# Attention over 32 heads: the values of two key groups multiplied in one visit to TensorE's column tiles, with a fourth probability buffer

## The chip, the cores and the metric

The kernel runs on one core of a Trainium2 chip. The metric is the device time of one execution in microseconds (us); a lower time is better. The engines are called PE (TensorE; its weight loads stand in the profile as PEld), DVE (VectorE), ACT (ScalarE), POOL (GpSimd) and SP (SyncE, which here only issues transfers). PSUM is the memory that PE writes its products to and that DVE and ACT read.

## The reference

Two transformer layers run over x of 2 x 2048 x 256. The change lies in the first layer's attention:

```python
Q = jax.nn.relu(x @ Wq + bq); K = jax.nn.relu(x @ Wk + bk); V = jax.nn.relu(x @ Wv + bv)
scores = jnp.einsum('bqhd,bkhd->bhqk', Qh, Kh) / np.sqrt(dh)      # 16 heads of 16 columns, T = 2048
scores = jnp.where(key_mask[:, None, None, :] == 0, NEG, scores)
scores = jnp.where(tril[None, None, :, :] == 0, NEG, scores)      # causal
attn = jax.nn.softmax(scores, axis=-1) * query_mask[:, None, :, None]
out = jnp.einsum('bhqk,bkhd->bqhd', attn, Vh).reshape(B, T, U) + x
```

The feed-forward parts, the second layer's attention over landmarks and its mixture of experts are untouched.

## The kernel before, in words

The function `attention` works on the 2 x 16 heads in eight **quads** of four heads (`NQ = 8`, `HQ = 4`). The program is written out, without loops, and each engine runs its own list of the same steps, which `plan` makes.

The softmax is done in two sweeps over the scores. In the first sweep ("first" steps, line 872) PE multiplies a query tile of 128 rows with up to 512 keys into one of three PSUM buffers `pf` (`NF = 3`), and DVE takes the maximum over the keys (line 971 for a tile without the diagonal, line 968 for the one with it; the latter ends in a short read of an accumulator). 160 such steps per quad give every query its maximum, which then goes as extra rows into the query operand. In the second sweep ("score" steps, line 897) PE makes the scores again, turned (128 keys on the partitions, up to 512 queries in a row), less the maximum, in one of three buffers `pst` (`NS = 3`); where the tile holds the diagonal, a small multiplication (line 901) adds the causal mask; and ACT writes their exponentials to `prob` in SBUF (line 942).

The keys of a query block of 512 rows (`NB = 4` blocks) are cut into **groups**: a key tile of 128 each, and for the diagonal a group of 512 columns, one of 384 + 128 and one of 256. The four blocks have 3, 7, 11 and 15 groups, together 36 per quad. A "values" step (line 913) multiplies the values of a group with its probabilities, adding into the PSUM buffer `po`: four heads side by side, each on its own strip of 32 columns of PE's array (`tile_position=(0, HV * h)`), in f32. All four heads' multiplications of a group are issued together. Such a stretch of line 913, from the first of its matmuls to the next matmul of another line, is called a **visit** here. All other matmuls of the attention use the whole width of the array.

What sets the order is `plan`: for each group g come its four score steps; among them are strewn first steps of the *next* quad (steps 2 to 32 of a quad, so the last quad has none, and the first quad's own run ahead of all in a prologue); then the values of group g - 2 (`LAG = 2`). After the last group of a block DVE copies `po` out ("take", line 993), and one step later PE turns it (line 924) and DVE divides by the sum ("turn", lines 999 to 1005). The waits that matter are these: a first step waits until DVE has finished the one three before it (`max_ok`); a score step waits until ACT has finished the one three before it (`exp_ok`); a values step waits for its group's exponentials; and ACT, before it writes group g into its buffer of `prob`, waits for the values of the group that had the buffer (`NP = 3` buffers).

Of the kernel before, what the change touches and what calls it, by code (L numbers as in the profile page):

```python
# [647 lines left out]
def attention(nc, qs_dram, ks_dram, vs_dram, kbias_dram, mask_dram, att_dram, slots_dram, B, T, C, HEADS, HV, ctx):  # L648
# [13 lines left out]
    NB = T // QB  # L662
# [22 lines left out]
    NG, N1 = len(groups), len(first)  # L685
    ends = [i for i, f in enumerate(first) if f[2] + f[3] == (f[1] + 1) * P]
    last = [max(g for g in range(NG) if groups[g][0] == qb) for qb in range(NB)]

    LAG, NP = 2, 3
    assert NG % NP == 0
    FROM, TO = 2, NG - 3
    cost1 = [f[3] + 64 for f in first]
# [1 line left out]

    def plan(with_first):
        steps, done, spent, passed = [], 0, 0, 0
        for g in range(NG):
            for hh in range(HQ):  # L700
                steps.append(("score", g, hh))
                if with_first and FROM <= g < TO:
                    passed += width[g]
                    due = sum(cost1) * passed / (HQ * sum(width[FROM:TO]))
                    while done < N1 and spent + cost1[done] / 2 <= due:
                        steps.append(("first", done, 0))
                        spent += cost1[done]
                        done += 1
            if with_first and g == TO:
                steps.append(("max", 0, 0))  # L710
            if with_first and g == TO + 1:
                steps.append(("rows", 0, 0))
            if g >= LAG:
                steps.append(("values", g - LAG, 0))
                if g - LAG in last:
                    steps.append(("take", last.index(g - LAG), 0))
            if g >= LAG + 1 and g - LAG - 1 in last:
                steps.append(("turn", last.index(g - LAG - 1), 0))
        assert done == (N1 if with_first else 0)
        steps += [("values", g, 0) for g in range(NG - LAG, NG)] + [("take", NB - 1, 0), ("turn", NB - 1, 0)]  # L720
        return steps

    prologue = [("first", i, 0) for i in range(N1)] + [("max", 0, 0), ("rows", 0, 0)]
# [54 lines left out]
    def quads(eng, body):  # L778

        for n in range(NQ):  # L780
            body(n, n % 2, plan(n < NQ - 1), n // 2)
# [5 lines left out]
    with nc.Block() as block:  # L787

        @block.sync
        def _(sp):  # L790
# [32 lines left out]
            for n in range(NQ - 1):  # L823
                body(n, n % 2, plan(True))
# [1530 lines left out]
def two_layers(nc, x, Wq, bq, Wk, bk, Wv, bv, gamma, beta, Wr, br, W1, b1, W2, b2, w_qkv, w_proj, router_wT, e_bias,  # L2355
# [32 lines left out]
    with nc.cleanup_on_exit():  # L2388
        with ExitStack() as first:
            shared, load = first_weights(nc, w, C, Wr.shape[1], first)  # L2390
            with ExitStack() as c:
                norm_exact(nc, flat(x), xn, mask, kbias, load, B, N // P, C, c)
            with ExitStack() as c:
                project_and_ffn(nc, xn, w, shared, qs, ks, vs, ffn, B, T, C, HEADS, HV, c)
        with ExitStack() as c:
            attention(nc, rows(qs), rows(ks), vs, kbias, mask, att, slots, B, T, C, HEADS, HV, c)
# [79 lines left out]
```

How the kernel before makes its waits and increments, by code:

```python
    def __call__(self, ins):  # L34
        self.n += 1
        ins.then_inc(self.sem, 1)
        self.eng.wait_ge(self.sem, self.base + self.n)
# [2 lines left out]
def set_identity(nc, pool, ident, id0, id_ok):  # L40
    nc.gpsimd.memset(ident[:], 0.0).then_inc(id0, 1)
    pool.wait_ge(id0, 1)
    nc.gpsimd.affine_select(out=ident[:], in_=ident[:], compare_op=ALU.not_equal, fill=1.0, base=0,
                            pattern=[[-1, P]], channel_multiplier=1).then_inc(id_ok, 1)
# [16 lines left out]
    def join(self, lane):  # L61
        if self.last[lane]:
            self.eng.wait_ge(self.sem, self.base + self.last[lane])
# [16 lines left out]
def wait(eng, sem, value):  # L81
    if not (isinstance(value, int) and value <= 0):
        eng.wait_ge(sem, value)
# [122 lines left out]
        @block.sync  # L207
        def _(sp):
            for g in range(G):
                ts_ = slice(g * TG, g * TG + TG)
                sp.dma_start(x[:, ts_, :], xt[:, ts_, :]).then_inc(x_in[g], 16)
            load_ahead(sp)
            for g in range(G):
                ts_ = slice(g * TG, g * TG + TG)
                sp.wait_ge(xn_ok, g * TG + TG)
                sp.dma_start(xn_dram.rearrange("(t p) c -> p t c", p=P)[:, ts_, :], x[:, ts_, :]).then_inc(stored, 16)
            sp.wait_ge(mask_ok, 1)
            sp.dma_start(mask_dram, st[:, MASK, :]).then_inc(stored, 16)
            sp.wait_ge(kb_ok, 1)
            HB = kbias_dram.shape[0] // B
            TB = T // B
            for b in range(B):
# [903 lines left out]
            def take(n, u, s):  # L1126
                act.wait_ge(turn_ok, n + 1)
```

## Time and profile before

| | |
|---|---|
| median of 3 runs | 2600.82 us (2597.34 to 2602.14) |
| the profiled execution, its own time | 2597.53 us |
| its span, first to last instruction | 2595.7 us |
| PE busy over the span | 1996.6 us (77%) |
| DVE busy | 1641.4 us (63%) |
| ACT busy | 983.7 us (38%) |
| values matmuls (line 913), weight loads not counted | 2560 |

The span is the profiler's, and the time beside it is that of the same execution as the device counts it, 1.8 us longer. Busy shares are means over stages with different limits. The values matmuls are 1280 in the code; each f32 one stands twice in the trace. The ends of matmuls are modelled, starts are not.

### The profile page before, as it was taken

The numbers are of one execution on the slowest core, as the hardware profiler recorded it, in microseconds if no ns is written. First come the engines' busy times: TensorE is split into PE (matmuls) and PEld (weight loads), VectorE is DVE, ScalarE is ACT, GpSimd is POOL, SyncE is SP. The second block draws the span as 40 slices with busy tenths as digits, with TensorE's granted clock in tenths as the row PEclk, the third lists the DMA queues.
The fourth block names the chain that finished last, engine by engine and source line by source line (L and its number), as shares of the span: only waits on it lengthen the run. The fifth ranks groups of instructions, "written<-read, shape, count | busy, mean of one in ns | idle before, by whom it ended". The sixth has DMA issues, their size and how long they took to land. (4 is left out here: it accounts for less than half of the span.)

```text
span 2595.7 us, 34291 instructions
## 1 busy us (share of the span) xinstructions
PE 1996.6 (77%) x11806; PEld 1095.2 (42%) x11807; DVE 1641.4 (63%) x3948; ACT 983.7 (38%) x1830; POOL 487.3 (19%) x554
## 2 busy tenths in 40 slices
PE   0029996899999999999996088686308979899986
PEld 0016661233333333333332055454208956688843
DVE  8964448887878778787830994575004389444446
ACT  1113320266666666666676012253002345322200
POOL 1210003000000000000000330111760057466610
PEclk9999995699999999999998589898558989999998
DMA  2046656602020201202001642001220053455565
GB/s 79 33 124 209 202 187 223 221 1 75 1 75 1 75 15 61 69 7 75 1 10 38 206 157 78 1 1 66 107 99 1 1 183 100 130 168 167 186 250 187
DMA packets 170570, 251.13 MB, mean 97 GB/s; under 512 B 18946, under 2 KB 140674, under 8 KB 168738
## 3 DMA queue, kind: packets, MB, share of 16 engines
q1 hardware_dynamic: 137666, 171.20, 20.8%
q0 software_dynamic: 20064, 65.16, 6.8%
q10 hardware_dynamic: 12672, 12.58, 1.4%
q8 instruction: 98, 1.61, 0.3%
q14 instruction: 70, 0.57, 0.1%
HBM read 124.49 MB, written 124.01 MB: 96 GB/s over the span
## 5 line engine op out<-in xcount | busy, mean ns | idle before, releaser
L942 ACT ACTIVATE c_prob<-c_pst 128x512 f32<-128x512 f32 (+1 forms) x1152 | 585.9, 577 | 431.8 <-PE c_pst L897 225.0
L971 DVE TENSOR_REDUCE c_mx<-c_pf 128x1 f32<-128x512 f32 x768 | 498.9, 684 | 45.0 <-PE c_pf L872 43.1
L872 PE MATMUL c_pf<-c_ka,c_qa 97*128 97x512 bf16 (+3 forms) x1280 | 444.2, 375 | 59.8 <-DVE c_mx L971 25.2
L897 PE MATMUL c_pst<-c_qa,c_ka 100*128 100x512 bf16 (+3 forms) x1280 | 418.7, 352 | 15.2 <-ACT c_prob L942 5.4
L913 PE MATMUL c_po<-c_prob,c_vh 128*32 128x512 f32 (+3 forms) x2560 | 290.0, 539 | 0.0
L968 DVE CUSTOM_DVE_ANT_0 c_spare<-c_pf,c_cut 128x128 f32<-128x128 f32 (+3 forms) x512 | 240.9, 483 | 67.2 <-PE c_pf L872 66.7
L872 PEld LDWEIGHTS c_pf<-c_ka,c_qa 97*128 97x128 bf16 x1280 | 124.2, 98 | 305.2 <-DVE c_mx L971 166.2
L897 PEld LDWEIGHTS c_pst<-c_qa,c_ka 100*128 100x128 bf16 x1280 | 123.6, 98 | 285.8 <-ACT c_prob L942 208.3
L857 POOL DMA_DIRECT2D s_att<-c_att x8 | 4.3, 537 | 929.1 <-DVE c_att L1005 929.1
L1646 POOL DMA_INDIRECT s_parts<-x_yr,x_tags x144 | 139.8, 971 | 86.2 <-DVE x_yr L2316 62.9
L1852 DVE SCALAR_TENSOR_TENSOR i_X<-i_pm,i_eyes 128x512 f32<-128x512 f32 x48 | 32.6, 690 | 171.4 <-PE i_pm L1755 169.3
L2204 PE MATMUL x_ps<-x_gu,x_xs 128*128 x576 | 137.2, 381 | 0.0
L1646 POOL DMA_INDIRECT s_slots<-x_rows,place x128 | 125.4, 979 | 35.2 <-issue 34.1
L262 PE MATMUL ln_pk<-ln_ident,ln_st 128*32 128x128 f32 x1 | 0.4, 372 | 167.1 <-DVE ln_st L322 167.1
L2302 DVE TENSOR_TENSOR x_h<-x_ps,x_sg 128x256 f32<-128x256 f32 x72 | 30.6, 425 | 143.8 <-ACT x_sg L2273 90.9
L2204 PEld LDWEIGHTS x_ps<-x_gu,x_xs 128*128 128x128 f32 x576 | 104.7, 192 | 11.5
L901 PE MATMUL c_pst<-c_negk,c_idb 128*128 128x128 bf16 x512 | 99.3, 222 | 0.0
L993 DVE COPY c_osb<-c_po 128x512 f32<-128x512 f32 x32 | 21.9, 685 | 102.2 <-PE c_po L913 102.2
L913 PEld LDWEIGHTS c_po<-c_prob,c_vh 128*32 128x32 f32 x2560 | 54.9, 108 | 75.0 <-issue 48.4
L1755 PE MATMUL i_pm<-invT,i_B 128*128 128x128 f32 x192 | 31.0, 293 | 69.3 <-issue 69.3
L1171 PE MATMUL d_pT<-d_ident,qbd 128*128 128x128 f32 x64 | 13.0, 371 | 86.5 <-DVE qbd L1240 86.5
L2240 PE MATMUL x_ps<-x_xT,x_gu 128*128 128x512 f32 x128 | 63.0, 639 | 20.0 <-DMA x_xT<-s_turned 20.0
(338 smaller groups left out, 3249.1 us busy)
## 6 DMA issues: line engine op xcount, KB each, us to landing
s_slots<-c_zero POOLq DMA_DIRECT2D x6, 3264.0 KB, 12.6
x_xr<-s_slots SPq DMA_DIRECT2D x72, 272.0 KB
x_rows<-s_parts SPq DMA_DIRECT2D x8, 2048.0 KB, 9.1
c_qa<-s_qs SPq DMA_DIRECT2D x32, 384.0 KB
c_ka<-s_ks SPq DMA_DIRECT2D x32, 384.0 KB
s_vs<-b_va SPq DMA_DIRECT2D x32, 256.0 KB, 3.5
c_vh<-s_vs SPq DMA_DIRECT2D x8, 1024.0 KB, 13.7
s_qs<-b_parts SPq DMA_DIRECT2D x16, 384.0 KB, 3.1
```

Of the source, the lines that this page charges most:

```text
L872: nc.tensor.matmul(pf[:, i % NF, 0:kn], qa[0:R0, s, hh, qt * P:(qt + 1) * P], ka[0:R0, s, hh, k0:k0 + kn], start=True, stop=True).then_inc ...
L897: mm = nc.tensor.matmul(pst[:, u % NS, at:at + qn], ka[0:R1, s, hh, kt * P:(kt + 1) * P], qa[0:R1, s, hh, qb * QB + q0:qb * QB + q0 + qn], ...
L901: mm = nc.tensor.matmul(pst[:, u % NS, at:at + P], idb[:], negk[:], start=False, stop=True)
L913: mm = nc.tensor.matmul(po[HV * h:HV * h + HV, q0:q0 + qn], vh[:, s, kt, h, :], prob[:, a % NP, h, at:at + qn], start=(kt == 0), stop=(a i ...
L942: nc.scalar.activation(prob[:, g % NP, hh, 0:w], pst[:, u % NS, 0:w], ACT.Exp).then_inc(exp_ok, 1)
L968: nc.vector.tensor_tensor_reduce(spare[:, j % 2, 0:kn], pf[:, a % NF, 0:kn], cut[:, W1 - kn:], 1.0, 0.0, ALU.add, ALU.max, mx[:, fh, qt, p ...
L971: nc.vector.tensor_reduce(mx[:, fh, qt, part:part + 1], pf[:, a % NF, 0:kn], AX.X, ALU.max).then_inc(max_ok, 1)
L1646: return nc.gpsimd.indirect_dma_start(out=dst, out_offset=bass.IndirectOffsetOnAxis(ap=index.bitcast(U32), axis=0), in_=src, in_offset=None)
L1755: mm = nc.tensor.matmul(pm[:, (i % 2) * NG + g, k, :], lhs[:, n, :], rhs[:, n, :], start=True, stop=True)
L1852: nc.vector.scalar_tensor_tensor(dst[:, g * 4:g * 4 + 4, :], pm[:, (i % 2) * NG + g], -1.0, eyes[:, e:e + 1, :].to_broadcast([P, 4, P]), A ...
L2204: mm = nc.tensor.matmul(pgu[:, m % 2, i, :], xs[:, m % 2, i, k, :], gu[:, k, bass.ds(e, 1), :].rearrange("p o n -> p (o n)"), start=(k == ...
L2240: mm = nc.tensor.matmul(pg[:, q % 2, i, :], gu[:, k, E + e, i * I:(i + 1) * I], xT[:, c % 2, k, :], start=(k == 0), stop=(k == K - 1))
```

## The change

`plan` keeps the number of a group whose values are due in a list. When the list holds two groups, or when the kept group is its block's last, it writes out all their values steps one behind the other. `NP` grows to 4. Nothing else differs: the score, first, take and turn steps have their old order among themselves, and each values step keeps its waits.

```diff
-    LAG, NP = 2, 3
+    LAG, NP = 2, 4
...
         steps, done, spent, passed = [], 0, 0, 0
+        kept = []
...
             if g >= LAG:
-                steps.append(("values", g - LAG, 0))
+                kept.append(g - LAG)
+                if len(kept) == 2 or g - LAG in last:
+                    steps += [("values", v, 0) for v in kept]
+                    kept = []
                 if g - LAG in last:
                     steps.append(("take", last.index(g - LAG), 0))
...
-        steps += [("values", g, 0) for g in range(NG - LAG, NG)] + [("take", NB - 1, 0), ("turn", NB - 1, 0)]
+        kept += range(NG - LAG, NG)
+        steps += [("values", g, 0) for g in kept] + [("take", NB - 1, 0), ("turn", NB - 1, 0)]
```

In PE's list for a stretch of the third block of a quad with first steps, before (`c_pf` is a first step, `c_pst` a score step, `c_po` the values; "32x512 x4" are the four heads):

```order
L913 MATMUL c_po<-c_prob,c_vh 32x512 x4
L897 MATMUL c_pst<-c_qa,c_ka 128x512
L872 MATMUL c_pf<-c_ka,c_qa 128x512
L897 MATMUL c_pst<-c_qa,c_ka 128x512
L872 MATMUL c_pf<-c_ka,c_qa 128x128
L872 MATMUL c_pf<-c_ka,c_qa 128x512
L897 MATMUL c_pst<-c_qa,c_ka 128x512
L872 MATMUL c_pf<-c_ka,c_qa 128x512
L897 MATMUL c_pst<-c_qa,c_ka 128x512
L872 MATMUL c_pf<-c_ka,c_qa 128x512
L872 MATMUL c_pf<-c_ka,c_qa 128x256
L913 MATMUL c_po<-c_prob,c_vh 32x512 x4
```

The same stretch in the changed kernel (its lines stand five further down, 918 for 913, 902 for 897, 877 for 872):

```order
L902 MATMUL c_pst<-c_qa,c_ka 128x512
L877 MATMUL c_pf<-c_ka,c_qa 128x512
L902 MATMUL c_pst<-c_qa,c_ka 128x512
L877 MATMUL c_pf<-c_ka,c_qa 128x128
L877 MATMUL c_pf<-c_ka,c_qa 128x512
L902 MATMUL c_pst<-c_qa,c_ka 128x512
L877 MATMUL c_pf<-c_ka,c_qa 128x512
L902 MATMUL c_pst<-c_qa,c_ka 128x512
L877 MATMUL c_pf<-c_ka,c_qa 128x512
L877 MATMUL c_pf<-c_ka,c_qa 128x256
L918 MATMUL c_po<-c_prob,c_vh 32x512 x8
```

The visit ahead of these score and first steps is gone, and the one behind them holds the values of both groups.

In PE's list of the last quad, which has no first steps, in the second block, before:

```order
L913 MATMUL c_po<-c_prob,c_vh 32x512 x4
L897 MATMUL c_pst<-c_qa,c_ka 128x512 x4
L913 MATMUL c_po<-c_prob,c_vh 32x512 x4
L897 MATMUL c_pst<-c_qa,c_ka 128x512 x4
L913 MATMUL c_po<-c_prob,c_vh 32x512 x4
```

And in the changed kernel:

```order
L918 MATMUL c_po<-c_prob,c_vh 32x512 x8
L902 MATMUL c_pst<-c_qa,c_ka 128x512 x8
L918 MATMUL c_po<-c_prob,c_vh 32x512 x8
```

Eight score steps now stand between two visits where four stood. Over a quad the visits fall from 34 to 19 (the last three groups of a quad were one visit already), 15 fewer; the lists of DVE, ACT, POOL and SP hold the same instructions in the same order.

## Rows read from the trace of the kernel before

**Rows 1.** Windows: prologue, third quad, last quad; busy us (instructions) of each engine, PEclk.

```profile
390.00:498.00 108.00, 78.22 (x165) 17.20 (x166) 93.05 (x233) 1.28 (x1) 24.42 (x22) 0.50 0.67 229
...
734.89:852.93 118.04, 111.88 (x723) 38.92 (x722) 94.76 (x252) 73.54 (x145) 0.54 (x1) 1.00 0.14 42
...
1325.05:1411.70 86.65, 79.34 (x554) 24.17 (x552) 6.11 (x19) 70.44 (x144) 0.53 (x1) 1.00 0.02 7
```

**Rows 2.** Waits in the third quad (734.89 to 852.93): us in total, times, longest.

```profile
ACT c_prob L942 <- PE c_pst L897: 30.7, 31, 2.3
PEld c_pst L897 <- ACT c_prob L942: 23.6, 38, 0.8
PEld c_pf L872 <- DVE c_mx L971: 17.3, 36, 1.1
```

**Rows 3.** Timeline, third quad, around two visits: start, us, engine, line.

```profile
780.52 0.39 PE L872 MATMUL c_pf<-c_ka,c_qa 97*128 97x512 bf16 x1
780.56 0.60 ACT L942 ACTIVATE c_prob<-c_pst 128x512 f32<-128x512 f32 x1
...
780.84 1.07 PE L913 MATMUL c_po<-c_prob,c_vh 128*32 128x512 f32 x8
...
781.84 0.39 PE L897 MATMUL c_pst<-c_qa,c_ka 100*128 100x512 bf16 x1
...
782.06 0.38 PE L872 MATMUL c_pf<-c_ka,c_qa 97*128 97x512 bf16 x1
...
782.48 0.69 DVE L971 TENSOR_REDUCE c_mx<-c_pf 128x1 f32<-128x512 f32 x1 [0.21 <-PE c_pf L872]
...
784.04 0.10 PEld L872 LDWEIGHTS c_pf<-c_ka,c_qa 97*128 97x128 bf16 x1 [0.48 <-DVE c_mx L971]
...
784.25 1.06 PE L913 MATMUL c_po<-c_prob,c_vh 128*32 128x512 f32 x8
...
785.25 0.39 PE L897 MATMUL c_pst<-c_qa,c_ka 100*128 100x512 bf16 x1
...
785.90 1.89 DVE L971 TENSOR_REDUCE c_mx<-c_pf 128x1 f32<-128x512 f32 x3 [0.38 <-PE c_pf L872]
```

**Rows 4.** Timeline of PE, third quad: a visit of 384 + 128 columns, one of 256.

```profile
803.89 1.07 PE L913 MATMUL c_po<-c_prob,c_vh 128*32 128x384 f32 x16
804.90 0.39 PE L897 MATMUL c_pst<-c_qa,c_ka 100*128 100x512 bf16 x1
...
807.21 0.64 PE L913 MATMUL c_po<-c_prob,c_vh 128*32 128x256 f32 x8
807.79 0.39 PE L897 MATMUL c_pst<-c_qa,c_ka 100*128 100x512 bf16 x1
```

**Rows 5.** Windows, third quad: from each removed visit to the next visit, 14 of them.

```profile
739.74:743.21 3.47, 3.40 (x20) 0.93 (x19) 2.53 (x9) 2.09 (x6) 0.00 (x0) 1.00 1.02 319
...
757.40:760.79 3.39, 3.39 (x31) 1.70 (x30) 3.02 (x7) 1.83 (x5) 0.00 (x0) 1.00 0.02 5
...
794.70:798.19 3.49, 3.49 (x31) 1.69 (x30) 2.60 (x8) 2.31 (x5) 0.00 (x0) 1.00 0.00 0
800.85:803.89 3.04, 3.04 (x18) 0.95 (x17) 2.53 (x6) 1.72 (x5) 0.00 (x0) 1.00 0.03 8
...
838.30:841.44 3.14, 3.14 (x19) 0.91 (x18) 2.88 (x7) 2.20 (x5) 0.00 (x0) 1.00 0.00 0
sum 49.81, PE 47.04 PEld 15.86 DVE 42.76 ACT 29.23 POOL 0.00; mean PE 3.36 PEld 1.13 DVE 3.05 ACT 2.09 POOL 0.00
```

**Rows 6.** Window, third quad: the fifteenth removed visit, past its first steps.

```profile
843.95:846.70 2.75, 2.74 (x28) 1.39 (x27) 0.50 (x3) 2.24 (x6) 0.00 (x0) 1.00 0.00 0
```

**Rows 7.** Timeline, last quad: one cycle of four scores and a visit.

```profile
1362.44 2.07 ACT L942 ACTIVATE c_prob<-c_pst 128x512 f32<-128x512 f32 x4 [0.33 <-PE c_pst L897]
...
1363.09 0.39 PE L897 MATMUL c_pst<-c_qa,c_ka 100*128 100x512 bf16 x1 [0.26 <-ACT c_prob L942]
...
1363.41 1.06 PE L913 MATMUL c_po<-c_prob,c_vh 128*32 128x512 f32 x8
...
1364.41 0.82 PE L897 MATMUL c_pst<-c_qa,c_ka 100*128 100x512 bf16 x3
```

**Rows 8.** Windows, last quad: from each removed visit to the next visit, 15 of them.

```profile
1379.81:1382.69 2.88, 2.62 (x17) 0.93 (x16) 1.03 (x4) 2.07 (x5) 0.00 (x0) 1.00 0.02 6
...
1399.47:1401.87 2.40, 2.14 (x14) 0.47 (x13) 0.00 (x0) 2.07 (x6) 0.00 (x0) 1.00 0.00 0
...
sum 38.14, PE 35.02 PEld 10.73 DVE 3.08 ACT 29.41 POOL 0.00; mean PE 2.33 PEld 0.72 DVE 0.21 ACT 1.96 POOL 0.00
```

## The prediction

> **What bounds the kernel now.** Only the attention's eight quads can change, so I read the windows by quad first. A quad with first steps takes 118.04 us, in which PE is busy 111.88, DVE 94.76 and ACT 73.54 [rows 1]. Taken alone this says that PE is the bound, at 95%. But the ends of matmuls are modelled, so I read the waits next: in the same quad PE's weight loads waited 23.6 us for ACT's exponentials and 17.3 for DVE's maxima, and ACT waited 30.7 us for scores [rows 2]. Engines that wait for each other in turn share a buffer that is too small for the burst, so the third view is the timeline, and it shows how [rows 3]. A visit starts at 780.84 and the first score after it at 781.84: for 1.00 us PE feeds nobody. DVE lives on the three `pf` buffers meanwhile, runs dry, and starts again at 782.48 after 0.21 us idle. It then falls behind again, for PE can issue a score and a first step in 0.44 us (781.84 to 782.06 is 0.22 for one), and DVE needs 0.60 for a wide maximum (three in 1.89, the first 0.69). At 784.04 the weights of the last first step have waited 0.48 us for a buffer, so at 784.25 PE enters the next visit with all three buffers full, and DVE works through them and is dry again for 0.38 us before 785.90.
>
> So in these quads DVE sets the pace between visits, and its own period is its work plus one dry spell per visit. The dry spell's length is the visit, less what three buffers hold. In the last quad ACT has DVE's part: the fourth score waits for ACT's first exponential (0.26 us), and ACT is dry for 0.33 us per visit [rows 7].
>
> **The change part by part.**
>
> *Price of a visit on PE.* A visit of 256 columns takes 807.21 to 807.79 = 0.58 us, one of 512 takes 1.00; so 256 columns cost 0.42 to 0.43, 512 cost 0.86, and 0.14 is fixed [rows 3, 4]. The 16 matmuls of 384 + 128 columns, in two pieces with weights of their own, take 1.01 [rows 4], so new weights inside a visit cost about 0.01 to 0.02. Going in costs more: 780.52 to 780.84 is 0.32 from a wide first step to the values, against 0.22 to a score [rows 3], 0.10 extra. A second group of 512 columns in the same visit therefore costs between 0.86 (columns alone) and 1.00 (nothing saved); I take 0.88, near the 384 + 128 visit, which is the same thing in small. A removed visit saves PE 1.00 + 0.10 - 0.88 = 0.22 us, and there are 15 x 8 = 120: 26 us, if PE were what is waited for.
>
> *Price on DVE, quads with first steps.* Per quad 14 pairs lie among first steps. For each pair the dry spell behind the removed visit goes away, and the one behind the doubled visit grows by the 0.88 us that the visit grows, since `pf` still holds three. The buffers are empty when DVE runs dry, before as after, so each cycle starts from the same state. The 14 windows from a removed visit to the next one sum to 49.81 us with DVE busy 42.76: 7.05 us dry [rows 5], 0.50 each. Each removed gap also gives back 0.08 to no one: maxima in a row start 0.60 apart but take 0.69 alone, so a maximum that no longer starts cold overlaps the one before it (0.69 - 0.60, about 0.08) [rows 3]. Per quad: 14 x 0.88 - 7.05 - 14 x 0.08 = 12.32 - 7.05 - 1.12 = +4.15 us; over seven quads +29.1. For the pair at 780.84 that is 0.88 - 0.21 - 0.08 = +0.59 us on 6.7.
>
> *Price on ACT.* The fifteenth pair of a quad has no first steps about it; ACT is dry for 2.75 - 2.24 = 0.51 behind the removed visit [rows 6], and exponentials in a row start (2.07 - 0.60) / 3 = 0.49 apart but take 0.60, so 0.11 more overlaps [rows 3, 7]: 0.88 - 0.51 - 0.11 = +0.26, seven times, +1.8. In the last quad the 15 windows sum to 38.14 with ACT busy 29.41, 8.73 dry [rows 8]: 15 x 0.88 - 8.73 - 15 x 0.11 = +2.8 us. The plain pairs there lose most (0.33 dry each); those beside a block's turning (2.88 with ACT busy 2.07) lose least.
>
> *What costs nothing.* ACT's wait for a buffer of `prob`: with four, group g needs the values of group g - 4, and the doubled visit that holds them stands ahead of g's scores in PE's list; with three buffers it would have had to wait for a visit that itself waits for it. A score's exponentials are done long before a doubled visit wants them, since a pair's younger group was scored two groups earlier. Take, turn and the next quad's loads keep their places; the take still follows its block's last values.
>
> *Sum.* 29.1 + 1.8 + 2.8 = +33.7 us on the profiled execution's own 2597.5, so 2631.2. The median of the runs is 3.3 us above that execution; I put the forecast between the two readings, at **2633 us**, slower by 1.2%.
>
> *Two rules weighed.* The rows price entering and leaving the column tiles at 0.22 us per visit [rows 3, 4]. The Trainium skill, "TensorEngine Tiling (Array Packing)", Key Properties, says that changing the tiling mode drains TensorE, which fits that price in sign. By it alone every removed visit is a gain and the time would be that of the first rival. The same page's PSUM Bottleneck section speaks against: tiling speeds up TensorE but not the emptying of PSUM, which may become the bottleneck. The dry spells and waits in the trace agree with that one, and by it the sum stays as above.
>
> **The rivals.**
>
> *Faster: PE paces all.* For it: PE is busy in 47.04 of 49.81 us of the windows, and in four of the 14 throughout, as 3.39 of 3.39 and 3.49 of 3.49 beside the diagonal's small multiplications [rows 5]. There the 0.22 us would really be saved. Against it: a load that waits 0.48 us for DVE ahead of a visit [rows 3]. If it holds everywhere: 2597.5 - 26 = 2571 us.
>
> *No change: a mixture.* A pair that PE paces gives -0.22, one that DVE paces +0.30 (4.15 / 14). At 58% of PE-paced pairs the sum is nil, 2597 to 2601 us. Four of 14 is 29%, and two groups in a row give DVE twice as long to fall behind, so I expect fewer than that.
>
> *Slower still: the clock.* In the prologue, where matmuls are busy 78.22 of 108 us, the granted clock is 0.50; in the quads it is 1.00 [rows 1]. In the last quad PE's stretches of waiting grow. If the clock fell there to 1.2 GHz, a pair would take about 3.5 for the scores, which ACT paces, and 2 x 1.88 for the visit, 7.3 in place of 5.2 (twice the 2.40 of [rows 8] and 0.4): 15 x 2.1 = 31 us more than the sum, about 2662 us. Against it: the last quad holds 1.00 with PE busy 79.34 of 86.65, and the change takes less than a tenth of that share.
>
> **How the numbers follow.** The ledger above has a chance of 0.78. Its own range is 2612 (the four PE-paced windows of 14 save 0.22 each where the ledger charges them 0.29 on average, 2 us per quad, 14 in all, and a few us of the median's spread) to 2648 (a second group at 1.00: 120 x 0.12 = 14 more). PE-paced has 0.09, the mixture 0.08, the clock 0.05. For 8 in 10 the range takes in the mixture at the low end and nearly the clock case at the high: 2600 to 2660. A measurement of this kernel can tell about 0.2%, 5 us, from no change. Slower by more than that: 0.78 + 0.05 = 0.83; within it 0.08; faster 0.09.
>
> **What would show it.** If the steps are right, the seven quads' period goes from 118.0 to about 122.4 us, and the last quad's window from 86.65 to about 89.5. In a quad, DVE busy stays near 94.8 us and only its idle time grows; behind a doubled visit it is dry for 1.1 to 1.4 us where it was dry for 0.2 to 0.6, and ACT in the last quad for 1.2 where it was 0.33. A doubled visit of 512 + 512 takes 1.88 us from its first matmul to the next score; 2.0 would show that nothing is saved on PE. It is wrong if a pair of groups in the third block takes under 6.7 us, if PE waits less for `c_mx` in a quad than before, or if the granted clock in the quads leaves 1.00.

## The result, and the profile after

The changed kernel takes 2628.07 us (median of 6 runs, 2626.74 to 2631.33) against 2600.32 before (6 runs): a ratio of 1.011, 95% interval 1.0097 to 1.0123, 28 us slower. The forecast was 2633. The profiled execution took 2627.85 us, 30.3 more than the one before, and the attention's eight quads account for it (7 x 4.03 and 2.70 below make 30.9). Windows of the changed kernel, third quad and last quad (columns as in [rows 1]):

```profile
742.73:864.80 122.07, 112.55 (x723) 39.35 (x722) 93.29 (x252) 74.48 (x144) 0.54 (x1) 1.00 0.13 40
...
1353.35:1442.70 89.35, 81.56 (x554) 26.51 (x552) 6.17 (x19) 68.96 (x144) 0.53 (x1) 1.00 0.02 7
```

A quad with first steps takes 122.07 us where it took 118.04, the last quad's window 89.35 where it had 86.65 [rows 1]. PE, DVE and ACT have the same instructions; DVE is busy 1.5 us less per quad and still ends 4.0 later, so its idle time has grown by 5.5 (from 23.3 to 28.8). The clock is 1.00 in both. Three of the waits of that quad, which answer to [rows 2], and one of the kernel before that is not shown there:

```profile
PEld c_pf L877 <- DVE c_mx L976: 26.7, 54, 1.5
...
DVE c_mx L976 <- PE c_pf L877: 11.3, 9, 1.5
...
PEld c_pst L902 <- ACT c_prob L947: 5.0, 18, 0.5
```

```profile
DVE c_mx L971 <- PE c_pf L872: 6.2, 14, 0.9
```

PE's weight loads for first steps now wait 26.7 us for DVE's maxima instead of 17.3, and DVE's full maxima wait 11.3 us for PE instead of 6.2. PE waits for DVE between the visits, and DVE waits for PE behind them.

The loads of the score steps seem to have stopped waiting for ACT (5.0 us instead of 23.6), but that is a matter of names. In the kernel before, 26 of the 38 waits of that row [rows 2], 20.5 of its 23.6 us, are the first score load behind a visit, none longer than 0.84. The one behind the visit at 780.84 [rows 3] is this:

```profile
781.83 0.10 PEld L897 LDWEIGHTS c_pst<-c_qa,c_ka 100*128 100x128 bf16 x1 [0.84 <-ACT c_prob L942]
```

The last exponential before it, begun at 780.56 and 0.60 long, was over at 781.16. The 0.84 us are the visit itself: the loads of its values take 0.16 of its 1.00 us, and the score's load comes as it ends. The same 0.84 behind a doubled visit carries the name "issue" (794.41 below). Without the loads behind visits, score loads wait 3.1 us for ACT in the quad before and 3.7 after, so ACT held PE up little in either.

The timeline around one doubled visit in the third block shows the waits between PE and DVE:

```profile
792.35 0.10 PEld L877 LDWEIGHTS c_pf<-c_ka,c_qa 97*128 97x128 bf16 x1 [0.48 <-DVE c_mx L976]
...
792.56 1.92 PE L918 MATMUL c_po<-c_prob,c_vh 128*32 128x512 f32 x16
...
794.41 0.10 PEld L902 LDWEIGHTS c_pst<-c_qa,c_ka 100*128 100x128 bf16 x1 [0.84 <-issue]
794.42 0.39 PE L902 MATMUL c_pst<-c_qa,c_ka 100*128 100x512 bf16 x1
...
794.64 0.38 PE L877 MATMUL c_pf<-c_ka,c_qa 97*128 97x512 bf16 x1
...
795.06 1.89 DVE L976 TENSOR_REDUCE c_mx<-c_pf 128x1 f32<-128x512 f32 x3 [1.24 <-PE c_pf L877]
```

The visit takes 1.86 us from its first matmul to the next score, against 1.00 for a single one [rows 3]. PE enters with the buffers full, as before, but DVE is dry for 1.24 us behind it, where the same place in the kernel before had 0.38. The two cycles of the third block that followed each other as 777.53 to 784.25 and 784.25 to 791.42 before, 13.89 us, are now 7.27 and 7.59, together 14.86. Ten pairs of the third quad lie between two visits that the change doubles. Their windows, from one such visit to the next, sum in the kernel before to

```profile
sum 65.82, PE 64.06 PEld 21.04 DVE 56.75 ACT 41.52 POOL 0.00; mean PE 6.41 PEld 2.10 DVE 5.67 ACT 4.15 POOL 0.00
```

and in the changed kernel, with the two just named, to

```profile
785.29:792.56 7.27, 6.91 (x36) 1.77 (x35) 6.02 (x15) 4.91 (x9) 0.00 (x0) 1.00 0.01 2
792.56:800.15 7.59, 6.77 (x36) 1.85 (x35) 6.35 (x17) 4.56 (x9) 0.00 (x0) 1.00 0.00 1
...
sum 68.82, PE 65.30 PEld 21.10 DVE 55.66 ACT 42.55 POOL 0.00; mean PE 6.53 PEld 2.11 DVE 5.57 ACT 4.25 POOL 0.00
```

DVE was dry for 65.82 - 56.75 = 9.07 us in them and is now dry for 68.82 - 55.66 = 13.16. A pair has grown by 0.30 us: 0.41 more dry, 0.11 less busy. In the last quad it is ACT; its timeline, which answers to [rows 7]:

```profile
1388.71 1.92 PE L918 MATMUL c_po<-c_prob,c_vh 128*32 128x512 f32 x16
...
1390.57 0.82 PE L902 MATMUL c_pst<-c_qa,c_ka 100*128 100x512 bf16 x3
1391.00 4.03 ACT L947 ACTIVATE c_prob<-c_pst 128x512 f32<-128x512 f32 x8 [1.19 <-PE c_pst L902]
...
1391.65 2.35 PE L902 MATMUL c_pst<-c_qa,c_ka 100*128 100x512 bf16 x5 [0.26 <-ACT c_prob L947]
```

Eight exponentials in a row take 4.03 us and ACT is then dry for 1.19, where it was dry for 0.33 behind each four.

### The profile page after: what moved, and what is told of

It is laid out like the page before. It is cut to its first block and busy times, and to the rows that moved or that the text cites. A ratio compares the mean times of both kernels' runs of the same rounds, so it can differ in the third digit from the quotient of the medians.

```text
span 2626.0 us, 34290 instructions
## 1 busy us (share of the span) xinstructions
PE 2002.9 (76%) x11806; PEld 1100.5 (42%) x11807; DVE 1631.2 (62%) x3948; ACT 988.7 (38%) x1830; POOL 486.4 (19%) x554
## 5 line engine op out<-in xcount | busy, mean ns | idle before, releaser
L877 PE MATMUL c_pf<-c_ka,c_qa 97*128 97x512 bf16 (+3 forms) x1280 | 455.8, 377 | 82.9 <-DVE c_mx L976 47.5
L918 PE MATMUL c_po<-c_prob,c_vh 128*32 128x512 f32 (+3 forms) x2560 | 265.2, 534 | 0.0
L918 PEld LDWEIGHTS c_po<-c_prob,c_vh 128*32 128x32 f32 x2560 | 67.3, 109 | 120.0 <-issue 88.3
```

What stands on the lines that cost most here:

```text
L877: nc.tensor.matmul(pf[:, i % NF, 0:kn], qa[0:R0, s, hh, qt * P:(qt + 1) * P], ka[0:R0, s, hh, k0:k0 + kn], start=True, stop=True).then_inc ...
L918: mm = nc.tensor.matmul(po[HV * h:HV * h + HV, q0:q0 + qn], vh[:, s, kt, h, :], prob[:, a % NP, h, at:at + qn], start=(kt == 0), stop=(a i ...
```

## The experiments

Three theories stood at the start. **A**, the prediction's: a doubled visit outlasts what three PSUM buffers hold, so the engine that empties them runs dry for longer than the two single visits cost together. **B**: the fourth probability buffer costs by itself. **C**: the doubled visit takes PE longer than two single ones. The timeline alone speaks against C (1.86 us against 2 x 1.00). The kernel before ran beside each set of kernels, at 2598.34, 2598.35 and 2598.01 us; the ratios are to it.

**1. The buffer alone.**

```diff
-    LAG, NP = 2, 3
+    LAG, NP = 2, 4
```

> The kernel before with a fourth probability buffer and nothing else. Theory A (a doubled visit outlasts the three PSUM buffers, so DVE, and in the last quad ACT, run dry): the buffer costs nothing, 2600 us within 5, a quad of 118.0 us. Theory B (the buffer itself, its place in SBUF or ACT's waits for it, costs): most of the 28 us that the change lost, about 2625. Theory C (the doubled visit takes PE longer than two single ones): 2600, as A.

Measured: 2598.02 us, ratio 0.9997 (0.9987 to 1.0006). Its third quad:

```profile
734.12:852.19 118.07, 111.88 (x723) 38.90 (x722) 94.73 (x252) 73.55 (x145) 0.54 (x1) 1.00 0.14 42
```

The quad and every busy time are those of [rows 1], within 0.03 us. B falls.

**2. Less work for DVE, with single and with doubled visits.** Both kernels leave out half of DVE's work on a tile without the diagonal: they take its maximum from the first 256 columns only:

```diff
-                            nc.vector.tensor_reduce(mx[:, fh, qt, part:part + 1], pf[:, a % NF, 0:kn], AX.X,
+                            nc.vector.tensor_reduce(mx[:, fh, qt, part:part + 1], pf[:, a % NF, 0:kn // 2], AX.X,
```

> The kernel before, but the maximum over a tile without the diagonal (line 971) reads only the first 256 of 512 columns, so the shift of the softmax is a smaller one; DVE gets about 96 x 0.27 = 26 us per quad less to do (0.34 in place of 0.60 for one). Theory A: DVE no longer paces, PE waits little, the quad falls from 118 to about 107 to 110 us and the prologue by up to 25: 2500 to 2530 us. If PE paced already: only the prologue gains, about 2577.

> The changed kernel with the same halved maxima. Theory A: with DVE light PE paces the quads with first steps, so a removed visit now saves its 0.22 us: 98 pairs x 0.22 = 21 less there, 2.6 more in the last quad, so about 15 us below the single form with halved maxima. Theories B and C: it stays about 28 us above the single form.

Measured: 2522.97 us single (0.9719, 0.9703 to 0.9736) and 2512.67 doubled (0.9675, 0.9659 to 0.9691). The doubled form is now 10.3 us the *faster*. A quad with first steps and the last quad, of the single form:

```profile
701.44:811.09 109.65, 106.85 (x723) 39.36 (x722) 71.86 (x252) 72.63 (x145) 0.54 (x1) 1.00 0.16 45
1249.68:1336.00 86.32, 79.25 (x554) 24.15 (x552) 5.94 (x18) 70.43 (x144) 0.53 (x1) 1.00 0.02 7
```

and of the doubled form:

```profile
697.05:804.64 107.59, 104.27 (x723) 41.39 (x722) 70.92 (x252) 72.13 (x144) 0.54 (x1) 1.00 0.15 46
1235.05:1324.00 88.95, 81.49 (x554) 26.55 (x552) 5.95 (x18) 68.96 (x144) 0.53 (x1) 1.00 0.02 7
```

With DVE at 72 us per quad the pairing gives 109.65 - 107.59 = 2.06 us; with DVE at 95 it took 4.03. The order of instructions on PE is the same in both comparisons, so C, which would make the pairing dear in both, falls. In the last quad, where the halved maxima have no part, the pairing takes 2.63 us, about the 2.70 of the kernels with whole maxima. The gain per quad is less than the 14 x 0.22 = 3.1 that was expected: 2.06 over 15 visits is 0.14 each, so the doubled form is 10.3 us ahead and not 15. The single form confirms the other half: with DVE light the quad falls by 8.4 us, with the same list on PE, so PE was not what paced it.

**3. A deeper ring in the last quad.** There are no first steps there, so the scores may use all six banks. `bank` holds both rings, `pf` its upper three; the score, mask and exponential lines take `pst[:, u % depth(n)]`:

```diff
+    bank = ps("c_pst", [P, NS + NF, QB])
+    pf, pst = bank[:, NS:], bank
+    def depth(n):
+        return NS + NF if n == NQ - 1 else NS
...
-                        wait(pe, exp_ok, n * (NG * HQ) + max(u - (NS - 1), 0))
+                        wait(pe, exp_ok, n * (NG * HQ) + max(u - (depth(n) - 1), 0))
```

> The kernel before; in the last quad, which has no first steps, scores use all six banks of the two rings in place of three. Theory A: ACT no longer runs dry there, its 144 exponentials then take 128 x 0.49 + 16 x 0.28 = 67 us and PE's own stream about 71, so the last quad falls from 86.65 to 72 to 76 us: 2586 to 2590. If a visit or something else paced the last quad and not the depth of the ring: 2600.

> The changed kernel with six score banks in the last quad. Theory A: the doubled visit no longer empties ACT's ring there, so the pairing costs nothing in the last quad: it takes about 70.9 us from its first exponential to its last, as in the single form with six banks, or up to 2 less; the whole about 2612, the seven other quads still at 122.1. If the pairing cost is the visit's own: the last quad stays 2.6 above the single form's.

Measured: 2584.06 us single (0.9947, 0.993 to 0.9963), 2609.45 doubled (1.0041, 1.0027 to 1.0055). The last quad from its first exponential to the end of the last, in the kernel before, the changed one, and the single and the doubled form with six banks:

```profile
1325.05:1409.60 84.55, 77.48 (x530) 23.47 (x532) 5.94 (x18) 70.43 (x144) 0.53 (x1) 1.00 0.02 7
```

```profile
1353.35:1440.54 87.19, 79.69 (x530) 25.82 (x532) 5.94 (x18) 68.96 (x144) 0.53 (x1) 1.00 0.02 7
```

```profile
1324.35:1395.22 70.87, 70.60 (x530) 23.79 (x532) 5.95 (x18) 68.44 (x144) 0.53 (x1) 1.00 0.02 9
```

```profile
1353.31:1422.66 69.35, 68.54 (x530) 26.08 (x532) 5.95 (x18) 67.88 (x144) 0.53 (x1) 1.00 0.02 9
```

The single form falls from 84.55 to 70.87 us, with PE busy 70.60. The 72 to 76 expected were for the window of [rows 1], which ends 2.1 us later; there it is 73.0. So with three banks the pairing lost 2.6 us in the last quad and with six it gains 1.5: depth of the ring, and nothing else in that quad, turns its sign.

**4. Four buffers for first steps, two for scores,** with the six in the last quad (`NF, NS = 4, 2` in the code of experiment 3).

> The kernel before with four buffers for first steps and two for scores in the first seven quads (six for scores in the last). Theory A: the dry spells of DVE, 0.50 us behind a visit, are covered by one more buffered maximum (0.60), so DVE is hardly dry behind a visit; PE or ACT's two buffers pace then, 110 to 115 us a quad in place of 118: 2535 to 2565. Against it: with two score buffers a score waits for the exponential two before it, which could hold PE up as much.

> The changed kernel with the same four and two buffers. Theory A: a doubled visit's dry spell falls from 1.2 us to about 0.7, so a quad falls from 122.1 by 15 x 0.5 = 7 to about 115, and the distance to the single form falls from 4 us a quad to between -1 and 3: 2565 to 2580. Theory C (the visit itself costs): the distance to the single form stays 28 us.

Measured: 2571.21 us single (0.9899, 0.9881 to 0.9917) and 2582.13 doubled (0.9935, 0.9918 to 0.9951). Quads take 115.70 and 117.84 us:

```profile
730.47:846.17 115.70, 111.33 (x723) 36.76 (x722) 94.87 (x252) 76.00 (x144) 0.54 (x1) 1.00 0.14 43
```

```profile
734.86:852.70 117.84, 110.89 (x723) 38.49 (x722) 93.37 (x252) 76.28 (x145) 0.54 (x1) 1.00 0.14 42
```

The pairing costs 2.14 us a quad where it cost 4.03, within the -1 to 3 that A gave. Behind the doubled visit that stood at 792.56 above, DVE is dry for 0.65 us in place of 1.24, less by about the 0.60 of one maximum:

```profile
782.72 1.92 PE L923 MATMUL c_po<-c_prob,c_vh 128*32 128x512 f32 x16
...
785.22 1.89 DVE L981 TENSOR_REDUCE c_mx<-c_pst 128x1 f32<-128x512 f32 x3 [0.65 <-PE c_pst L882]
```

But the run also takes a buffer from the scores, so it does not show how much of the 1.9 us is the added buffer alone. Both times missed their ranges. The doubled form's quad fell by 4.2 us where 7 was expected (2582 us against 2565 to 2580). The single form's fell by 2.3 where 3 to 8 was expected (2571 against 2535 to 2565), and its waits name the price of the two score buffers:

```profile
PEld c_pst L902 <- ACT c_prob L947: 46.8, 96, 0.8
```

Here too 21 us are loads behind a visit. Without them PE's score weights wait about 25 us for ACT where they waited 3.1.

**5. A first step ahead of the first score,** with single and with doubled visits. At the start of a group, where a visit (or a take or turn) stands just ahead, one of the group's first steps goes first:

```diff
             for hh in range(HQ):
+                if with_first and hh == 0 and FROM < g < TO and done < N1 and steps[-1][0] not in ("score", "first"):
+                    steps.append(("first", done, 0))
+                    spent += cost1[done]
+                    done += 1
                 steps.append(("score", g, hh))
```

> The kernel before, with one of a group's first steps moved ahead of its first score, so that DVE's next tile comes 0.22 us sooner after a visit. Theory A: the dry spells behind about 28 visits per quad shrink by up to 0.22 each: up to 6 us per quad, about half of it where PE or ACT paces instead, so 112 to 116 us a quad, 2560 to 2585. If the dry spells do not pace the quads: 2600.

> The changed kernel with one first step ahead of the first score after a visit. Theory A: behind a doubled visit DVE is always dry, by 1.1 to 1.5 us, so the full 0.22 us counts at each of about 16 visits among first steps: 3.5 us a quad, from 122.1 to about 118.6; the whole about 2603. The distance to the single form with the same step ahead (115.5) stays 3 to 4 us a quad, as nothing is added to the ring. If something else than DVE's dry spells makes the doubled visits dear: less than 1 us a quad.

Measured: 2580.6 us single (0.9934, 0.9917 to 0.995), a quad 115.5; 2619.24 doubled (1.0077, 1.0061 to 1.0094), a quad 120.52. The single form came out as expected. The doubled form gained 1.6 us a quad, not 3.5, and its distance to the single form is 5.0, not 3 to 4. DVE does start sooner; the timeline of the doubled form at the visit that stood at 792.56 above:

```profile
788.80 1.92 PE L922 MATMUL c_po<-c_prob,c_vh 128*32 128x512 f32 x16
...
791.08 1.34 DVE L980 TENSOR_REDUCE c_mx<-c_pf 128x1 f32<-128x512 f32 x2 [1.02 <-PE c_pf L881]
```

It is dry for 1.02 us in place of 1.24, the whole 0.22, but over a quad less than half of that arrives at the end:

```profile
739.43:859.95 120.52, 111.43 (x723) 39.23 (x722) 93.97 (x252) 72.73 (x144) 0.54 (x1) 1.00 0.13 41
```

DVE's idle time fell by 2.2 us (28.8 to 26.6) and not 3.5, and its busy time rose by 0.7 (93.29 to 93.97). The 1.6 lies between A's 3.5 and the "less than 1" that was to speak against it; why the idle time fell no further was not settled.

**6. Both: a first step ahead, with four and two buffers.**

> Four buffers for first steps and two for scores, with a first step ahead as well. Theory A: with four buffers DVE is hardly dry behind a single visit, so the step ahead has nothing left to shorten, while the first score comes 0.22 us later and ACT's two buffers pace: 115 to 117 us a quad against 115.7 without it, 2566 to 2580. If the two gains add: 113 us a quad, 2552.

Measured: 2597.58 us (0.9999, 0.999 to 1.0009): a miss, the gains do not only fail to add, they undo each other. A quad takes 119.79 us, where 115 to 117 was expected. The wait of PE's score matmuls, after their weights, for ACT, in the single form of experiment 4 and here:

```profile
PE c_pst L902 <- ACT c_prob L947: 2.1, 7, 0.4
```

```profile
PE c_pst L906 <- ACT c_prob L951: 6.0, 23, 0.4
```

It grows by 3.9 us, close to the 4.1 by which the quad does, and PE's matmuls do not wait for DVE at all. The waits point to ACT's two buffers, as A had it, but at a higher price; with three of them, in experiment 5, the same step ahead was a gain.

**7. A version meant to beat both.** Experiment 5's step ahead and experiment 3's six banks, on single visits, with doubled visits in the last quad alone (`if with_first or len(kept) == 2 or g - LAG in last`, `NP = 4`).

> A version meant to beat both: the kernel before with a first step ahead of the first score, six score banks in the last quad, and the pairing of values in the last quad alone, where with six banks it gained 1.5 us (70.87 to 69.35). Theory A: the three parts lie in different places and add up: seven quads at 115.5 and a last one at 69.4, so 2580.6 - 13.7 - 1.5 = 2565 us. If the gains overlap: 2570 or more.

Measured: 2564.21 us (0.9872, 0.9855 to 0.9888), the fastest of the kernels that take the whole maximum, 34 us below the kernel before and 64 below the changed one. A quad with first steps and the last quad, first to last exponential:

```profile
728.72:844.20 115.48, 110.19 (x723) 38.93 (x722) 95.55 (x252) 71.81 (x145) 0.54 (x1) 1.00 0.14 42
1306.06:1375.41 69.35, 68.53 (x530) 26.07 (x532) 5.94 (x18) 67.88 (x144) 0.53 (x1) 1.00 0.02 9
```

The parts add up: 115.48 and 69.35 are what each gave alone.

## Why the prediction was right, and where it missed

- **What paces.** Right in the main. PE is busy 95% of a quad by its modelled ends, yet DVE with 80% sets the pace: taking DVE's work away shortened the quad by 8.4 us, and saving PE's work did not. The reading that PE also waits 23.6 us for ACT was wrong: 20.5 of it are the visits themselves. The ledger does not use it.
- **The visit on PE.** A second group costs 0.86 us (1.86 less 1.00), the lower bound, and not the 0.88 taken; 15 visits x 0.02 are 0.3 us a quad. A quad grew by 4.03 us where the sum said 4.15 + 0.26 = 4.41, so that is most of the sum's own miss. The forecast was 4.9 us too high in all: 2.4 are these visits (120 x 0.02), and 1.6 are the allowance for the median, which came out 0.2 above the profiled execution and not 1.8.
- **The ledger of dry spells.** Right in its form, as the dry spell's growth by just the added visit shows (0.38 + 0.86 = 1.24), and the sign turns with the depth of the ring and with DVE's load. The pair at 780.84, which it put at +0.59 us, grew by 0.55 (6.72 to 7.27), and the ten pairs above by its mean of 0.30 each. Singly they differ: eight grew by 0.15 to 0.70, two shrank by 0.10 and 0.13. So the mean is right, and the even price for each pair is not. The overlap that it charged at 0.08 per removed gap is seen as DVE busy 93.29 in place of 94.76, 1.5 us for 1.1. The prediction's own list said that DVE busy would stay near 94.8, which left this term out: that line missed.
- **The last quad.** 2.64 us, from the same instruction to the same one, for 2.8.
- **What costs nothing.** Right for the fourth buffer (experiment 1).
- **The rivals.** "PE paces all" needed DVE to be light; in the runs where it is, it comes true at 2.06 us a quad. A removed visit gave less than its 0.22 in both stages that PE paces, or nearly does: 0.14 us with the light maxima, and 0.10 (1.52 over 15) in the last quad with six banks. The mixture shows in part: the four pairs whose window PE filled changed by -0.10, 0.15, 0.18 and 0.51 us. The first of these, beside the third block's diagonal, took 6.77 us (791.42 to 798.19) and takes 6.67 (800.15 to 806.82). That is under the 6.7 which the prediction had named as a sign of being wrong; for that pair the ledger was wrong, for the mean it was not. The clock stayed at 1.00.
- **The two rules.** The Trainium skill, "TensorEngine Tiling (Array Packing)", Key Properties, has a change of tiling mode drain TensorE. In sign the runs agree: where PE paces, a removed visit saves time, 0.14 us each in the light kernels. The page's PSUM Bottleneck section, that the emptying of PSUM may bind once tiling has sped TensorE up, points the way the time went: seven quads at +4.0 us and a last one at +2.6. No run here shows that the speed of the tiles is the reason; what the timelines show is that DVE and ACT run out of tiles to empty while a visit lasts.

## What to carry to other kernels

Fewer and longer visits of one kind saved PE a little here, 0.14 us each, and starved the engine that lives on the PSUM ring meanwhile. Compare the visit's length with what the ring holds in the consumer's time: where the consumer is already dry behind each visit, joining two adds the second visit's whole length to one dry spell and only takes the old dry spell, here 0.86 against 0.50, off the other. A deeper ring, or an item for the starved engine first behind the visit, comes before longer visits; with single visits each gained by itself, and the two together did not.

## What was not expected

The six banks that a stage shares between two rings are worth more when the idle ring's are lent: in the last quad three more banks for scores gave 13.7 us of 84.6. And two remedies for the same dry spell, four buffers and the step ahead, gave 2.3 and 2.5 us a quad apart, but together the quad took 119.79 us, 1.8 more than with neither. And a wait can carry the name of an engine that was already done: the 0.84 us that a score load "waited for ACT" behind each visit were the visit.
